# Norms split over neighbouring stages, and the layer 2 convolution of a unit in three pieces around scores and values

## The chip, the cores and the metric

One Trainium2 chip, a program on 8 of its cores. There are four images; image i is computed by cores 2i and 2i + 1. Both compute all of layers 0 to 2 for the image, each of them half of layer 3's tokens. The cores exchange nothing. The metric is the device time of the slowest core in microseconds (us). The engines of a core are TensorE (PE, its weight loads PEld), VectorE (DVE), ScalarE (ACT), GpSimd (POOL) and SyncE (SP, which issues the DMAs).

## The reference

`x` has shape (4, 128, 32, 32) and goes through four layers; the shape stays. On the chip an image is a tile of 128 channels (partitions) by 1024 tokens (columns). In short:

```
# layer 0: deformable convolution, then MLP
xn = ln(x);  x1 = gelu(ln(depthwise3x3(xn)));  offset, m = x1 @ off_w, softmax(x1 @ mask_w)
x = x + dcnv3_core(xn @ inp_w, offset, m) @ out_w          # bilinear gather of 9 points x 16 groups
x = x + gelu(ln(x) @ mlp_w1 + b1) @ mlp_w2 + b2
# layer 1: attention over all 1024 tokens
x = gamma * softmax(q @ k + q @ pos) @ v + x
# layer 2: windows of 8 x 8, 8 heads; a 9 x 9 depthwise convolution ("gaze") of v is added
q, k, v = ln(x) @ qkv_w;  out = softmax(4 q k + bias) @ v + conv9x9(v)
x = x + out @ proj_w;  x = x + gelu(ln(x) @ fc1 + b1) @ fc2 + b2
# layer 3: queries of all tokens, keys and values of 4 x 4 and 8 x 8 patches
x = x + concat(branch1, branch2) @ wo;  x = x + gelu(ln(x) @ w1 + b1) @ w2 + b2
```

`ln` is over the 128 channels: `(x - mean) / sqrt(var + eps) * g + b`.

## The kernel before, in words

The program is a row of stages. Each is a `Phase` with one `nc.Block()`: inside a block every engine has its own list of instructions and the engines wait for one another by semaphores; at the end of a block all engines meet. In order: `conv_layer` (layer 0, tag `l0`), `norm_mlp` (`l0m`), `global_projections` and `global_attention` (layer 1, `l1p`, `l1a`), `window_qkv` and `window_attention` (layer 2, `l2q`, `l2a`), `norm_mlp` (`l2m`), `patches_and_queries`, `patch_keys_values`, `patch_attention` (layer 3, `l3f`, `l3kv`, `l3a`), `norm_mlp` (`l3m`). Ahead of `l0m` and of `l2m` stands a block of its own in which only SyncE does something (`fetch`, L1966): it issues the load of the convolution's bands (6 MB) or of layer 3's patch weights (5 MB).

**The norm** (`LayerNorm`) works on chunks of 512 columns, two per image (in layer 3's second half 256 columns, also two). Its steps for a chunk: `centre` (TensorE multiplies by I - 1/C, two passes in f32), `square` (ScalarE), `variance` (TensorE, one product per 128 tokens), `gains` (ScalarE: centred times g), `root` (ScalarE, Sqrt), `inverse` (VectorE), `spreads` (TensorE brings 1/std back to all channels, one product per 128 tokens), `scale` (VectorE), and the shift by b. All of it stands at the start of the stage that uses it: first both chunks' centres, then both variances, then both spreads.

**The MLP** (`norm_mlp`) splits each f32 operand into a high and a low fp32r part and adds three products (`three_products`, L322 to L324). Four hidden pieces m per chunk n: `rise(n, m)` on TensorE, Gelu on ScalarE (L391), high part (L402) and low part (L406) of the hidden piece on VectorE, `fall(n, m)` on TensorE; `add(n)` (L411) on VectorE. ScalarE needs another table for Sqrt than for Gelu or Exp (`ph.table`, L202).

**The end of layer 0:** behind the main loop TensorE turns the last tile's result (L684) and projects it (L688); VectorE copies between (L885) and adds to `x` (L890). The first half of `x` has been complete for long by then.

**Layer 1's attention** (`global_attention`) goes over 8 tiles of 128 queries; values are taken two tiles at a time (`values(g, i)`), and `residual(g)` adds 256 columns to `x`.

**Layer 2's attention** (`window_attention`) goes over 8 units of two windows. For a unit u: `scores(u)` (TensorE, 16 small products), `before_exp(u)` (VectorE: bias, largest, subtract), `exponentials(u)` (ScalarE), `after_exp(u)` (VectorE: sum, reciprocal), `normalize(u)` (GpSimd), `flips(u)` (TensorE), `evacuate(u)` (ScalarE), `values(u)` (TensorE), `keep(u)` (ScalarE). The convolution runs between: first the image of v is turned in batches of four columns (`turn_columns`, evacuated in turn by ScalarE and VectorE through two PSUM places), then 32 quads of channels are convolved, each by 24 products of 32 columns (L1400), `DONE` saying how many are done ahead of which unit. Behind it the result is turned (`turn_conv`), copied, and projected (`project_conv`, `project_mixed`). The order on TensorE is written out by hand:

```python
for u in range(UNITS):
    mid = DONE[u] + (DONE[u + 1] - DONE[u]) // 2
    if u + 2 < UNITS:
        scores(u + 2)
    convolve(DONE[u], mid)
    if u == UNITS - 2:
        turn_conv()
    flips(u)
    convolve(mid, DONE[u + 1])
    if u == UNITS - 1:
        project_conv()
        project_mixed(range(0, NW // 2))
    values(u)
```

## Time and profile before

| what | value |
|---|---|
| median of 3 runs | 672.1 us (671.85 to 674.85) |
| profiled execution | 673.53 us |
| its slowest core (core 2), span | 672.0 us |
| spans of the eight cores | 663.6 to 672.0 us |
| TensorE, VectorE, ScalarE, GpSimd busy in core 2 | 578.2, 475.9, 368.5, 371.4 us |

The span runs from the first to the last instruction of a core; the execution's own time holds 1.5 us more around it. Busy time is a sum over the whole span and says nothing of a single stage; the sections below go by stages. "L402" is line 402 of the kernel.

### The profile page before, as it was taken

How to read it: one execution, taken by the hardware profiler on the slowest of the kernel's cores; microseconds unless marked ns; L12 is line 12 of the kernel's file. 1: busy time of each engine (PE TensorE's matmuls, PEld its weight loads, DVE VectorE, ACT ScalarE, POOL GpSimd, SP SyncE). 2: the span in 40 equal slices, each digit the busy share in tenths (PEclk: the TensorE clock that was granted, in tenths of full speed). 3: DMA queues.
4: the chain of work that ended last, by engine and by line, in shares of the span. 5: the costliest groups of instructions: out<-in, count | busy, mean ns of one | idle time of the engine just before them, and what ended most of it. 6: DMA issues, size and time to landing. Idle time of an engine off the chain costs nothing. (4 is left out here: it accounts for less than half of the span.)

```text
span 672.0 us, 15355 instructions; the slowest of 8 cores (663.6 to 672.0 us)
## 1 busy us (share of the span) xinstructions
PE 578.2 (86%) x5574; PEld 517.5 (77%) x5574; DVE 475.9 (71%) x663; ACT 368.5 (55%) x502; POOL 371.4 (55%) x226
## 2 busy tenths in 40 slices
PE   6868989999999999999999996976976666887566
PEld 5548978999999999999999995745763455565356
DVE  1867999999999998888888875464745553162544
ACT  3475566568755775667656742636647233353245
POOL 2139989999999999999999970002011121001120
PEclk9969999999999999999999997687999596777797
DMA  8100000000000000000000001900000000440000
GB/s 250 42 0 1 2 2 1 1 2 1 3 1 1 1 3 1 2 1 2 2 2 1 2 2 47 329 0 1 1 16 1 2 4 3 156 157 1 2 1 17
DMA packets 2521, 17.95 MB, mean 27 GB/s; under 512 B 784, under 2 KB 1168, under 8 KB 1936
## 3 DMA queue, kind: packets, MB, share of 16 engines
q1 hardware_dynamic: 2448, 16.97, 7.8%
q8 instruction: 47, 0.77, 0.5%
q14 instruction: 26, 0.21, 0.1%
HBM read 16.70 MB, written 0.26 MB: 25 GB/s over the span
## 5 line engine op out<-in xcount | busy, mean ns | idle before, releaser
L675 PE MATMUL l_banks<-l_vs,l_wgt_t 128*128 128x88 f32 x2304 | 345.8, 259 | 4.5 <-DVE l_picked L901 4.2
L675 PEld LDWEIGHTS l_banks<-l_vs,l_wgt_t 128*128 128x128 f32 x2304 | 343.5, 191 | 6.3 <-issue 6.2
L806 POOL TENSOR_TENSOR l_wgt<-l_hx,l_hy 128x1024 f32<-128x1024 f32 x144 | 310.3, 2174 | 21.5 <-PE l_banks L657 17.1
L657 PE MATMUL l_banks<-cst,l_wgt 128*128 128x128 f32 x1152 | 311.8, 273 | 1.9 <-POOL l_wgt L806 1.9
L750 ACT ACTIVATE l_wgt_t<-l_banks 128x1024 f32<-128x1024 f32 x144 | 147.5, 1025 | 121.7 <-PE l_banks L675 118.4
L657 PEld LDWEIGHTS l_banks<-cst,l_wgt 128*128 128x128 f32 x1152 | 202.7, 176 | 3.0 <-issue 3.0
L901 DVE TENSOR_TENSOR l_picked<-l_banks,l_pick 128x704 f32<-128x704 f32 x144 | 127.2, 884 | 33.5 <-PE l_banks L675 32.6
L907 DVE TENSOR_REDUCE l_core<-l_picked 128x8 f32<-128x792 f32 x128 | 123.4, 965 | 0.0
L873 DVE TENSOR_TENSOR l_hx<-l_om,cst 128x1152 f32<-128x1152 f32 x32 | 50.0, 1566 | 0.0
L732 ACT ACTIVATE l_hx<-l_hx 128x1152 f32<-128x1152 f32 x32 | 37.1, 1160 | 9.4 <-DVE l_hx L873 9.4
L737 ACT ACTIVATE l_hx<-l_hx 128x1152 f32<-128x1152 f32 x32 | 37.0, 1156 | 0.2
L1355 POOL TENSOR_TENSOR l2a_prob<-l2a_prob,l2a_stat 128x512 f32<-128x512 f32 x8 | 8.3, 1044 | 44.0 <-DVE l2a_stat L1486 44.0
L202 ACT ACT_TABLE_LOAD x11 | 14.1, 1283 | 31.9 <-PEq L1962 12.9
L1034 POOL TENSOR_TENSOR l_q_low<-l1p_q,l_q_high 128x512 fp32r<-128x512 f32 x2 | 2.5, 1267 | 51.4 <-ACT l_q_high L1028 51.4
L1667 POOL MEMSET l3f_raw<- 128x128 f32 x1 | 0.2, 205 | 41.0 <-POOLq L191 41.0
L789 POOL TENSOR_TENSOR l_hd<-l_om,cst 128x288 f32<-128x288 f32 x16 | 12.5, 782 | 18.2 <-DVE l_om L475 18.2
L1258 POOL MEMSET l_image<- 128x128 f32 (+1 forms) x2 | 0.5, 260 | 38.0 <-POOLq L1074 38.0
L798 POOL TENSOR_TENSOR l_hy<-l_hd,l_om 128x288 f32<-128x288 f32 x16 | 13.8, 861 | 7.5 <-ACT l_om L494 7.5
L1400 PEld LDWEIGHTS l2a_work<-l2a_turned,bands 128*32 128x32 f32 x768 | 10.0, 131 | 10.1 <-issue 10.1
L1400 PE MATMUL l2a_work<-l2a_turned,bands 128*32 128x32 f32 x768 | 12.0, 219 | 6.4 <-issue 5.7
L878 DVE TENSOR_TENSOR l_pick<-l_strip,cst 128x792 f32<-128x792 f32 x16 | 17.2, 1078 | 0.0
L1525 ACT ACTIVATE l2a_prob_t<-l2a_flip 128x512 f32<-128x512 f32 x8 | 4.8, 597 | 21.4 <-PE l2a_flip L1410 21.4
(328 smaller groups left out, 808.5 us busy)
## 6 DMA issues: line engine op xcount, KB each, us to landing
bands<-in_bands SPq DMA_DIRECT2D x1, 6144.0 KB, 22.5
conv<-in_conv SPq DMA_DIRECT2D x1, 4096.0 KB, 18.9
late<-in_late SPq DMA_DIRECT2D x1, 2496.0 KB, 15.0
conv<-in_conv SPq DMA_DIRECT2D x1, 1024.0 KB, 6.7
cst<-in_cst SPq DMA_DIRECT2D x1, 876.5 KB, 9.7
x<-in_x SPq DMA_DIRECT2D x2, 256.0 KB, 4.4
early<-in_early SPq DMA_DIRECT2D x1, 344.0 KB, 5.4
rows<-in_rows SPq DMA_DIRECT2D x1, 344.0 KB, 7.0
```

The lines of the kernel that those rows point to most:

```text
L202: act.activation(self.sb(f"table_{func.name}", [P, 1])[:, :], of, func)
L657: last = pe.transpose(flip[n % 2][:, p, :], wgt[:, n % 3, p].rearrange("t r x -> t (r x)"), const(cst, "ident"))
L675: last = pe.matmul(val[n % 2][:, p, 0:SC], wgt_t[:, n % 2, p, :], vs[:, g].rearrange("p c k -> p (c k)"), start=True, stop=True)
L732: act.activation(d, d, ACT.Abs).then_inc(abs_ready, 1)
L737: act.activation(d, d, ACT.Relu, scale=-1.0, bias=1.0).then_inc(hx_ready, 1)
L750: act.activation(wgt_t[:, n % 2], flip[n % 2], ACT.Copy).then_inc(evacuated, 1)
L806: pool.tensor_tensor(wgt[:, n % 3], hx[:, i % 2, u * UP:(u + 1) * UP, :].unsqueeze(2).broadcast_to([P, UP, STRIP, W]), hy[:, i % 2, u * UP ...
L873: dve.tensor_tensor(hx[:, i % 2, at:at + PP], points(om, i, 0, at, PP).unsqueeze(2).broadcast_to([P, PP, W]), const(cst, "iota_x").unsquee ...
L878: dve.tensor_tensor(pick[:, i % 2], points(located.strip, i, 0).unsqueeze(2).broadcast_to([P, HPT, NS]), const(cst, "iota_s").unsqueeze(1) ...
L901: dve.tensor_tensor(picked[:, u * UP:(u + 1) * UP], val[s][:, :, 0:SC].rearrange("p m (c k) -> p m c k", k=NS), pick[:, i % 2, u * UP:(u + ...
L907: dve.tensor_reduce(core[:, i // 2, at:at + GC], picked[:, g * PT:(g + 1) * PT].rearrange("p n c k -> p c n k"), AX.XY, ALU.add).then_inc( ...
L1400: last = pe.matmul(work[i * QUADRANT:(i + 1) * QUADRANT, n // HALF, n % HALF * W:(n % HALF + 1) * W], taps[:, n, a, i, :], turned[:, n * J ...
```

## The change

1. `LayerNorm` takes the PSUM places of its chunks one by one. A new class `NextNorm` holds a norm in two parts: `first` is done for the first half of the columns at the end of the stage before, `second` in the stage that uses it. This is so for layer 0's MLP, layer 2's projections, layer 2's MLP and layer 3's MLP. For layer 2's MLP the halves are image columns 0 to 15 and 16 to 31, since these are complete in this order.
2. `norm_mlp` begins with the high and low part of the first half; the second half's norm stands between its first products. The shift is taken into the low part by one operation, so one ScalarE operation per chunk goes.
3. The two lone `fetch` blocks go; the loads are issued by SyncE within the block of the MLP.
4. `window_attention`: four PSUM places for turned columns instead of two, 9 batches instead of 10 (GpSimd clears the last four columns), GpSimd masks all keys ahead of its first normalization, 8 quads ahead of the first unit, scores three units ahead and after the flips, the rest of a unit's quads in three pieces, and turning and projecting of the convolution one unit earlier.

```diff
+class NextNorm:
+    def first(self, ph, cen, spread):
+        return LayerNorm(ph, [(cen, spread)], lambda n: self.part(self.x, 0), lambda n: self.scaled[:, 0:self.size], self.gain, self.shift, self.cst, size=self.size, tag="next_")
+    def second(self, ph, cen, spread, scaled):
+        return LayerNorm(ph, [(cen, spread)], lambda n: self.part(self.x, 1), lambda n: scaled[:, :], self.gain, self.shift, self.cst, size=self.size)
...
@@ norm_mlp, TensorE @@
-                norm.on_pe(pe)
+                norm.centre(pe, 0)
...
+                pe.wait_ge(x_low, 1)
+                rise(0, 0)
+                norm.variance(pe, 0)
+                rise(0, 1)
+                norm.spreads(pe, 0)
+                rise(0, 2)
+                rise(0, 3)
+                pe.wait_ge(x_low, 2)
+                for m in range(MT):
+                    rise(1, m)
+                    fall(0, m)
+                for m in range(MT):
+                    fall(1, m)
@@ norm_mlp, ScalarE @@
-                norm.on_act(act)
+                high_x(0)
+                norm.square(act, 0)
+                norm.gains(act, 0)
+                norm.root(act, 0)
                 ph.table(act, ACT.Gelu, const(cst, "ident", 0, 1))
+                gelu(0, 0)
+                gelu(0, 1)
+                act.wait_ge(norm.scaled, 1)
+                high_x(1)
@@ norm_mlp, VectorE @@
-                    dve.tensor_tensor(xs[1][:, n, :], xn[:, n, :], xs[0][:, n, :], ALU.subtract).then_inc(x_low, 1)
+                    dve.scalar_tensor_tensor(xs[1][:, n, :], normed[n], ahead.shift, xs[0][:, n, :], ALU.add, ALU.subtract).then_inc(x_low, 1)
...
+                low_x(0)
+                norm.inverse(dve, 0)
+                norm.scale(dve, 0)
+                hidden(0, 0)
+                low_x(1)
@@ conv_layer, end of TensorE, ScalarE, VectorE @@
+                pe.wait_ge(added, CH // TILE)
+                nextnorm.centre(pe, 0)
+                nextnorm.variance(pe, 0)
                 pe.wait_ge(picked_ready, units)
                 flip_core(NT - 1, 0)
+                nextnorm.spreads(pe, 0)
                 project_core(NT - 1, 1)
...
+                ph.table(act, ACT.Sqrt, const(cst, "ident", 0, 1))
+                nextnorm.square(act, 0)
+                nextnorm.gains(act, 0)
+                nextnorm.root(act, 0)
...
+                nextnorm.inverse(dve, 0)
                 keep_core(NT - 1, 0)
+                nextnorm.scale(dve, 0)
                 add_core(NT - 1, 1)
@@ global_attention, TensorE @@
                     flips(n, 1)
+                    if n == NT - 1:
+                        pe.wait_ge(exp_ready, NT - 1)
+                        pe.wait_ge(out_read, NG // 2)
+                        nextnorm.centre(pe, 0)
...
+                nextnorm.variance(pe, 0)
+                values(NG - 1, 0)
+                nextnorm.spreads(pe, 0)
+                values(NG - 1, 1)
@@ window_qkv, TensorE @@
+                norm.centre(pe, 0)
+                pe.wait_ge(shifted, 1)
+                project(0, 0)
+                norm.variance(pe, 0)
+                project(0, 1)
+                norm.spreads(pe, 0)
+                project(0, 2)
+                pe.wait_ge(shifted, 2)
@@ window_attention @@
-    BATCHES = XI // JX
-    DONE = (0, 5, 11, 17, 23, 28, 32, 32, 32)
+    BATCHES = (PAD + W) // JX
+    DONE = (0, 8, 13, 18, 23, 28, 32)
...
+        landing = [work[:, 0], work[:, 1], flip.rearrange("p h m -> p (h m)"), out_ps.rearrange("p a n -> p (a n)")]
...
+                scores(2)
+                convolve(DONE[0], DONE[1])
                 for u in range(UNITS):
+                    parts = (DONE + (QUADS, QUADS, QUADS))[u + 1:u + 3]
+                    third = -(-(parts[1] - parts[0]) // 3)
+                    flips(u)
+                    convolve(parts[0], parts[0] + third)
+                    if u + 3 < UNITS:
+                        scores(u + 3)
+                    convolve(parts[0] + third, parts[0] + 2 * third)
+                    if u == len(DONE) - 2:
                         turn_conv()
+                    elif u == len(DONE) - 1:
                         project_conv()
+                    elif u == len(DONE):
                         project_mixed(range(0, NW // 2))
                     values(u)
+                    convolve(parts[0] + 2 * third, parts[1])
+                pe.wait_ge(added, NW // 2)
+                nextnorm.centre(pe, 0)
                 pe.wait_ge(out_read, UNITS)
                 project_mixed(range(NW // 2, NW))
+                nextnorm.variance(pe, 0)
+                nextnorm.spreads(pe, 0)
@@ patch_attention, end of TensorE @@
+                pe.wait_ge(added, HNT // 2)
+                pe.wait_ge(less_max, 2 * (HNT - 1))
+                nextnorm.centre(pe, 0)
                 projection(HNT - 2)
                 attend(HNT - 1)
+                nextnorm.variance(pe, 0)
                 projection(HNT - 1)
+                nextnorm.spreads(pe, 0)
@@ program @@
-            fetch(nc, [(taps[:, :, :, :, :].rearrange("p n a q y -> p (n a q y)"), bands_in)], bands_loaded)
+            fetched = [(taps[:, :, :, :, :].rearrange("p n a q y -> p (n a q y)"), bands_in)]
```

## Rows read from the trace of the kernel before

**Rows 1.** Span and mean granted clock of the slowest core.
```profile
core 2: 672.0 us, clock 0.915
```

**Rows 2.** Windows of core 2: stretch, length, busy time (instructions) by engine, clock, DMA.
```profile
20.00:411.00 391.00, 375.06 (x3566) 363.22 (x3564) 346.38 (x405) 243.57 (x271) 334.85 (x176) 0.99 0.01 2
...
416.44:428.57 12.13, 10.58 (x36) 8.19 (x36) 2.33 (x5) 7.63 (x13) 0.00 (x0) 0.50 0.98 324
...
416.44:443.79 27.35, 23.96 (x84) 18.20 (x84) 12.94 (x24) 13.86 (x22) 0.00 (x0) 0.71 0.68 231
...
498.41:511.91 13.50, 11.15 (x48) 6.52 (x48) 4.67 (x12) 10.32 (x22) 3.39 (x5) 1.00 0.07 20
...
512.21:531.55 19.34, 11.44 (x104) 8.53 (x105) 11.54 (x16) 9.39 (x13) 0.61 (x1) 0.72 0.01 2
...
531.55:560.80 29.25, 21.18 (x952) 16.43 (x952) 17.81 (x32) 9.29 (x18) 10.10 (x12) 0.79 0.02 4
...
560.80:578.09 17.29, 12.69 (x104) 8.20 (x104) 3.42 (x7) 4.16 (x8) 1.11 (x2) 0.67 0.00 1
...
579.58:607.72 28.14, 24.41 (x84) 18.51 (x84) 13.03 (x24) 13.85 (x22) 0.00 (x0) 0.71 0.57 187
...
653.93:669.89 15.96, 12.29 (x68) 10.85 (x68) 8.01 (x24) 10.06 (x22) 0.00 (x0) 0.79 0.03 10
```

**Rows 3.** Timeline, end of layer 0: start, duration, instruction [idle before, releaser].
```profile
406.22 3.93 PE L675 MATMUL l_banks<-l_vs,l_wgt_t 128*128 128x88 f32 x34
...
411.13 1.85 DVE L907 TENSOR_REDUCE l_core<-l_picked 128x8 f32<-128x792 f32 x2
...
415.06 0.35 DVE L890 SCALAR_TENSOR_TENSOR x<-l_banks,vecs,x 128x128 f32<-128x128 f32 x1 [1.02 <-PE l_banks L688]
...
416.44 1.28 ACT L202 ACT_TABLE_LOAD   x1 [8.74 <-PEq L1962]
```

**Rows 4.** Timeline, layer 0's MLP, VectorE: first high part and last addition.
```profile
431.11 0.43 DVE L402 CAST l0m_hid_high<-l0m_hid 128x512 fp32r<-128x512 f32 x1 [1.03 <-ACT l0m_hid L391]
...
443.04 0.75 DVE L411 SCALAR_TENSOR_TENSOR x<-l0m_banks,vecs,x 128x512 f32<-128x512 f32 x1 [1.19 <-PE l0m_banks L324]
```

**Rows 5.** Timeline, end of layer 1's attention and layer 2's norm and projections.
```profile
494.43 0.36 PE L322 MATMUL l1a_out<-l1a_prob_t_high,l1a_v_low 128*128 128x256 f32 x1 [0.47 <-DVE l1a_prob_t_low L1140]
...
497.64 0.48 DVE L1145 SCALAR_TENSOR_TENSOR x<-l1a_out,vecs,x 128x256 f32<-128x256 f32 x1 [3.10 <-PE l1a_out L324]
...
502.32 2.03 PE L248 MATMUL l2q_banks<-cst,l2q_rstd 128*128 128x128 f32 x16
...
505.21 5.39 PE L1271 MATMUL l2q_banks<-l_xn,late 128*128 128x512 f32 x12 [0.86 <-ACT l_xn L267]
```

**Rows 6.** Timeline of TensorE in the unit loop, and the queue on the page.
```profile
539.16 0.67 PE L1400 MATMUL l2a_work<-l2a_turned,bands 128*32 128x32 f32 x53 [0.30 <-issue]
...
542.77 0.46 PE L1400 MATMUL l2a_work<-l2a_turned,bands 128*32 128x32 f32 x31 [1.65 <-issue]
...
558.41 0.54 PE L1400 MATMUL l2a_work<-l2a_turned,bands 128*32 128x32 f32 x20 [1.78 <-issue]
...
q8 instruction: 47, 0.77, 0.5%
```

**Rows 7.** Timeline, VectorE ahead of layer 2's convolution.
```profile
523.11 0.69 DVE L1475 TENSOR_TENSOR l2a_prob<-l2a_banks,l_bias 128x512 f32<-128x512 f32 x1 [2.07 <-PE l2a_banks L1380]
...
530.28 1.15 DVE L1490 COPY l2a_turned<-l2a_work 128x512 f32<-128x512 f32 x1 [1.34 <-PE l2a_work L1389]
```

**Rows 8.** Timeline, tail of layer 2's attention.
```profile
565.25 0.69 DVE L1507 COPY l2a_conv_t<-l2a_work 128x512 f32<-128x512 f32 x1 [5.57 <-PE l2a_work L1426]
...
575.04 0.37 ACT L1531 ACTIVATE l2a_mixed<-l2a_out,vecs 128x128 f32<-128x128 f32 x1 [4.93 <-PE l2a_out L1420]
```

**Rows 9.** Timeline, VectorE within one unit: its first and last instruction.
```profile
540.87 0.69 DVE L1475 TENSOR_TENSOR l2a_prob<-l2a_banks,l_bias 128x512 f32<-128x512 f32 x1 [0.59 <-PE l2a_banks L1380]
...
543.85 0.20 DVE L1486 RECIPROCAL l2a_stat<-l2a_stat 128x8 f32<-128x8 f32 x1
```

More of the change, by code:

```diff
@@ L330, in norm_mlp, with halves_by_column @@
+def halves_by_column(t, n):
+    return t[:, :].rearrange("c (y a u) -> c a y u", a=2, u=W // 2)[:, n]
+def norm_mlp(nc, tag, ahead, w1, b1, w2, b2, vecs, cst, split, result=None, fetched=None):
+    size, x, part = ahead.size, ahead.x, ahead.part
     with Phase(nc, tag) as ph:
         banks = ph.ps("banks", [P, 8, CH])
-        xn = ph.sb("xn", [P, count, size])
-        scaled = ph.sb("scaled", [P, count, size])
-        norm = LayerNorm(ph, banks, count, chunks(x, size), lambda n: scaled[:, n, :], column(vecs, g), column(vecs, b), cst, size=size)
@@ L335, in norm_mlp @@
-        xs = [ph.sb(f"x_{part}", [P, count, size], F32R) for part in ("high", "low")]
-        hid = ph.sb("hid", [P, count, MT, size])
-        hs = [ph.sb(f"hid_{part}", [P, count, MT, size], F32R) for part in ("high", "low")]
+        scaled = ph.sb("scaled", [P, size])
+        norm = ahead.second(ph, banks[:, 1, 0:size], banks[:, 3, 0:size], scaled)
+        normed = [ahead.scaled[:, 0:size], scaled[:, :]]
+        xs = [ph.sb(f"x_{part}", [P, 2, size], F32R) for part in ("high", "low")]
+        hid = ph.sb("hid", [P, 2, MT, size])
```

273 lines of the change are left out of this document (152 added, 121 removed).

## The prediction

> **What bounds the kernel now.** I read the spans of the cores first: the slowest, core 2, spans 672.0 us [rows 1], the whole execution took 673.53 us, and the median of the runs is 672.1. My sum is made against 673.53, so 1.4 us come off at the end. Then I cut the span at the borders of the stages with the view of windows [rows 2]. From 20 to 411 us layer 0 runs with TensorE busy 375 of 391 us at a granted clock of 0.99; the change leaves this loop alone. All that it touches lies in the 260 us behind it, where no engine is full. Three things are to be seen there.
>
> First, the norms. An MLP stage begins with a norm over both chunks: 12.13 us of the 27.35 us of layer 0's MLP stage pass before its first product, at clock 0.50, so 1.2 GHz [rows 2]. Only then does the chain "product, Gelu, high part, low part, product" start: first high part at 431.11, last addition ends 443.79, so 12.7 us [rows 4]. Layer 2's MLP takes 28.14, layer 3's (half the columns) 15.96 [rows 2].
>
> Second, the borders. Attention of layer 1 ends at 498.12 and the next block starts at 498.41: 0.3 us. Layer 0 ends at 415.41 and its MLP starts at 416.44: 1.0 us; layer 2's attention ends at 578.09, its MLP starts at 579.58: 1.5 us [rows 2, 3, 5]. The two dear borders are those with a block of SyncE alone between them.
>
> Third, layer 2's attention (65.9 us), in three pieces [rows 2]: 19.34 us until the convolution starts, 29.25 us until its last product, 17.29 us of tail. In the middle piece the unit loop looks as if it waited for scores, but the timeline of TensorE shows gaps put down to "issue", in the midst of runs of 32-column products. They open after equal counts: from the restart at 542.77 to the next gap there are 31 + 4 + 72 + 16 + 2 = 125 products, in the others 125 to 127, whatever the products are. From the restart at 539.16 to that at 558.41 there are six, so five periods of 3.85 us [rows 6]. 126 products with their weight loads are 252 instructions; the profile's page counts 47 packets of together 0.77 MB in an instruction queue [rows 6], 16 KB in each, 65 bytes for each of 252 instructions. So I read them as the arrival of code: 3.85 us per 126 products. The check: 952 products lie in the middle piece, 952 / 126 x 3.85 = 29.1 us, measured 29.25. The middle piece is bound by its number of instructions, not by its order.
>
> **The change, part by part.**
>
> *A. Layer 0 into its MLP.* Layer 0 now centres, squares and scales the first chunk in its tail. TensorE stands idle from 410.15 (end of the last run) to the last sums of VectorE, 412.98 [rows 3]: centre (two passes of 5.39 / 12 = 0.45: 0.9) and variance (about half of 2.03: 1.0) [rows 5] lie in this hole, the table load of 1.28 behind ScalarE's last evacuation too. The spreads (1.0, or 1.9 at 1.2 GHz) go ahead of the last projection, and the scaling (0.7) ahead of the last addition: +0.5 to +1.5, I take +0.9. The border loses the lone block: 1.03 - 0.29 = -0.75. It hid nothing but the issue of the big load, which now starts in the MLP's own block and is needed a stage later (layer 2's convolution; for the other one layer 3).
> In the MLP the first chunk needs only its high and its low part, and the second chunk's norm runs between the first products. The first Gelu waits for centre 0.9 to 1.9, product 0.7 to 1.3, variance 1.0 to 1.7, root 0.3, table 1.5, hand-offs 0.9; with its own 0.7 the first high part comes 6.0 to 8.3 us after the start; I take 7.2. From there to the end 12.7 us as before plus the second chunk's low part on VectorE (0.75), less some 0.5 of waits: 12.9. Together 20.1 against 27.35: -7.25. A: 0.9 - 0.75 - 7.25 = **-7.1** (-5 to -9).
>
> *B. Layer 1 into the projections of layer 2.* Here there is almost no hole: TensorE idles 0.47 us [rows 5]. Centre, variance and spreads (2.9 us at 2.4 GHz) go into its row, and the variance waits for ScalarE's table load (1.5) and square: +2.65 on attention's end. The projection block keeps 6 products (5.39), centre, variance, spreads of one chunk (2.9) and one wait for the second shift (0.8), then the window copies: 10.3 against 13.50 [rows 2], -3.2. B: **-0.55** (-1.8 to +0.8).
>
> *C. Layer 2's attention.* Four landing places instead of two, and one batch less: VectorE's row until the convolution is two times 2.3 us (bias, largest, subtract), four copies of 1.15 instead of five [rows 7, 9], one sum and reciprocal. Before, it waited in between, 2.07 us at once for scores [rows 7]; now its row is nearly closed and the convolution starts about 15.8 us after the block's start instead of 19.34: -3.5. The masks moved ahead on GpSimd (six of 0.6 us) end long before its first normalization; the clearing of the edge goes with them.
> The middle piece then holds 768 convolution products, 5 x 4 flips, 5 x 16 scores and 4 x 16 values, 932 instead of 952: 932 / 126 x 3.85 = 28.5 us, less 0.9 for code that is already there at its start (0 to 3.85): 27.6. The last product comes at 43.4 instead of 48.6: -5.2 with the earlier start in it (-4.3 to -8). That scores are issued before values shortens a chain which is not the longest.
> Tail: VectorE's copy of the turned convolution waited 5.57 us before, with the last unit's sum behind it [rows 8]. Now turning comes a unit earlier. From the last convolution product: scale and sums of units 6 and 7 (3.2 + 0.7 + 0.9 us), GpSimd 1.1, projection of the convolution, flips, values: I come to 12 us until the last result is kept, against 575.41 - 560.80 = 14.6 [rows 8]: -2.6 (-1.7 to -3.7). C: **-7.8** (-5 to -11).
>
> *D. Its border with the MLP.* Behind the last kept result before: 2.7 us. Now centre 0.9 to 1.9, the last projections 2.0, variance, root, reciprocal, spreads, scaling, one behind the other: 5.9 to 8.5, so +4.2 in the middle. The border: 1.49 - 0.29 = -1.2. The MLP: 20.3 against 28.14, -7.8. D: **-4.8** (-2.5 to -7.5).
>
> *E. Layer 3.* Of half size; the norm's parts lie beside two short chains: +1.15 in attention, and 13.1 against 15.96 in the MLP, whose chain from the first high part stays: **-1.65** (-0.5 to -3).
>
> Sum: -7.1 - 0.55 - 7.8 - 4.8 - 1.65 = **-21.9**. 673.5 - 21.9 = 651.6 for the profiled execution, less 1.4: **650.3 us**. The bounds are not all met at once; the forecast alone I give 644 to 657.
>
> The Trainium skill ("Runtime: NRT & Kernel Launch", section "Instruction fetch mechanics") says that code comes in blocks of 16 KB, 256 instructions, fetched while the current one runs, and that crossing a border is mostly hidden. The trace agrees with the block's size (125 to 127 products between gaps [rows 6]) and not with the hiding (gaps of up to 1.78 us there). By the rule the order of the loop would decide, and the result is rival 1.
>
> **Rivals.**
>
> 1. *The middle piece goes at VectorE's pace.* If the gaps aren't a rate but go away when scores come earlier, a unit costs VectorE's 540.87 to 544.05 = 3.2 us [rows 9] instead of 3.85 x 156 / 126 = 4.8 with five quads: 5 x 1.6 = 8 us more gained: 642.3. For it: VectorE waits for scores in the profile. Against it: the equal counts. Chance 0.12. This is what the Trainium skill's sentence, named above, would make of the time.
> 2. *The clock.* The MLPs and the two tails stay at 1.2 GHz as the norm does now (0.50 [rows 2]), since the new first stretch has small waits for the second chunk. Then each MLP is bound by TensorE at its end (+2.5 each in the large ones, +1), and tails by +1 each: 650.3 + 8 = 658.5. Chance 0.14.
> 3. *The table.* If ScalarE loads its table anew at each start (1.28 us [rows 3]) because the first operation there is no longer the one that loads it: four times, on the path: 655.4. Against it: layer 1's attention starts so and loads nothing. Chance 0.05.
> 4. *Slower.* The parts put into layer 1's attention tear holes before the densest stretches, and the clock falls to 1.2 GHz from there on through the projections and the convolution. The stage B and C stretches hold 11.2 + 11.4 + 21.2 + 12.7 = 56.5 us of busy TensorE [rows 2] at 0.67 to 1.00; if the part at full clock (some 35 us) doubles, +35 on the path, less the 21.9: 672.1 + 13 = 685. It decides from 22 us of loss on, two thirds of that. Against it: the clock was 1.00 in the projections even behind the waits. Chance 0.02.
> 5. *Nothing gained by the split*: the parts cost in the tails what they save behind; only C and borders stay: -9.8, 662.3. Chance 0.03.
>
> The forecast has 0.64. Range 641 to 659: it takes rivals 1, 2 and 3 and leaves out what is beyond. A measurement of this kernel tells apart about 0.5% (3.4 us). Faster by more than that: 0.96; within: 0.015; slower: 0.025 (rival 4 and what I can't name).
>
> **What would show it.** Right: each large MLP stage at 19 to 22 us with first high part 6 to 8 us in; borders without a lone block at 0.3 us; convolution start 15 to 17 us into layer 2's attention; gaps of "issue" still every 126 products, and the middle piece at 27 to 29 us; attention of layer 1 longer by 2 to 3 us. Wrong: a unit at 3.2 us (rival 1), granted clock near 0.5 through an MLP (2), an extra table load ahead of the first high part (3). The forecast fails most easily where I place TensorE's clock, and in the tail of layer 2.

## The result, and the profile after

The changed kernel took 663.86 us (median; 662.96 to 667.48), the kernel before 672.3 beside it: ratio 0.9862, 95% interval 0.9828 to 0.9896, so 9.3 us faster (7.0 to 11.6), where 21.9 were predicted. The profiled execution took 662.96 us; against the 673.53 of before that is 10.6 less. The times fall outside the predicted range. In some executions of any of these kernels four of the eight cores, or all, show a lower clock and the time is longer; the medians below include such executions, the ratios leave them out.

Spans and granted clocks of the slowest and the fastest core after [rows 1]:

```profile
core 0: 661.3 us, clock 0.916
...
core 3: 651.3 us, clock 0.926
```

The cores now lie 10 us apart, so one core doesn't tell the story. The table gives the mean over the eight cores of the time from the first TensorE product of a stage to that of the next (the border behind a stage is in it; the last column is the TensorE work of layer 3's MLP alone). Left out are the projections of layer 1 (10.0 us before, 9.4 after) and what layer 3 does ahead of its attention (19.6 and 19.5).

| kernel | layer 0's MLP | layer 1's attention | l2q | layer 2's attention | layer 2's MLP | layer 3's attention | its MLP |
|---|---|---|---|---|---|---|---|
| before | 27.5 | 42.5 | 14.1 | 66.4 | 30.0 | 23.8 | 15.6 |
| after | 24.3 | 45.6 | 13.7 | 59.1 | 26.4 | 25.3 | 14.6 |
| difference | -3.2 | +3.1 | -0.4 | -7.3 | -3.6 | +1.5 | -1.0 |

Layer 2's attention brings three fifths of the gain, which is 12.0 us on the mean of the cores. Each large MLP brings half of what was summed for it, and attention of layer 1 takes back what one of them brings. The windows of core 0 that answer to those of [rows 2] (first ten us of layer 0's MLP, the whole of it, l2q, layer 2's attention in three pieces with its border, layer 2's MLP):

```profile
415.84:425.88 10.04, 9.07 (x27) 6.79 (x28) 1.54 (x4) 5.99 (x9) 0.00 (x0) 0.50 0.90 304
415.84:438.95 23.11, 19.78 (x66) 14.32 (x66) 12.01 (x22) 10.63 (x16) 0.00 (x0) 0.73 0.80 272
495.95:511.29 15.34, 11.77 (x30) 6.36 (x30) 3.72 (x10) 8.57 (x19) 3.38 (x5) 0.78 0.06 18
511.29:526.42 15.13, 9.84 (x101) 7.96 (x102) 10.96 (x17) 9.05 (x13) 4.98 (x8) 0.74 0.00 1
526.42:554.65 28.23, 21.27 (x939) 16.84 (x943) 15.53 (x28) 7.80 (x15) 5.21 (x5) 0.72 0.02 4
554.65:573.50 18.85, 15.45 (x142) 10.66 (x141) 5.54 (x12) 7.73 (x15) 2.08 (x2) 0.81 0.01 2
573.50:596.49 22.99, 19.02 (x66) 13.81 (x66) 12.02 (x22) 10.63 (x16) 0.00 (x0) 0.79 0.58 228
```

The first row is the one to read: until the first high part TensorE is busy 9.07 of 10.04 us, at a granted clock of 0.50. Its work there runs at 1.2 GHz. What the other engines do in that stretch, ScalarE's timeline and three rows of VectorE's (answering to [rows 3, 4]):

```profile
415.84 1.28 ACT L422 ACT_TABLE_LOAD   x1 [3.72 <-PEq L647]
417.13 0.72 ACT L422 ACTIVATE l0m_x_high<-ahead,vecs 128x512 fp32r<-128x512 f32 x1
...
422.06 0.17 ACT L267 ACTIVATE l0m_std<-l0m_banks 128x4 f32<-128x4 f32 x1 [2.87 <-PE l0m_banks L247]
422.25 1.28 ACT L202 ACT_TABLE_LOAD   x1
```

```profile
425.27 0.69 DVE L283 TENSOR_TENSOR l0m_scaled<-l0m_scaled,l0m_banks 128x512 f32<-128x512 f32 x1 [2.75 <-PE l0m_banks L253]
425.88 0.42 DVE L450 CAST l0m_hid_high<-l0m_hid 128x512 fp32r<-128x512 f32 x1
...
438.20 0.75 DVE L458 SCALAR_TENSOR_TENSOR x<-l0m_banks,vecs,x 128x512 f32<-128x512 f32 x1 [1.30 <-PE l0m_banks L329]
```

A table load of 1.28 us stands ahead of the very first high part of x. The first high part of the hidden layer comes 10.04 us in, on all eight cores between 10.0 and 10.1, and behind it 13.07 us pass to the end of the last addition (12.9 to 13.1 on the eight cores).

The projections' block of layer 2 has two lengths: 12.0 to 12.1 us on cores 2, 3, 5 and 6, 15.0 to 15.4 on the other four. TensorE's rows of core 0, then those of core 2:

```profile
495.99 1.10 PE L242 MATMUL l2q_banks<-x,cst 128*128 128x512 f32 x2 [0.91 <-PEq L1135]
498.11 2.05 PE L1344 MATMUL l2q_banks<-l_xn,late 128*128 128x512 f32 x2 [1.03 <-ACT l_xn L1360]
```

```profile
496.06 1.10 PE L242 MATMUL l2q_banks<-x,cst 128*128 128x512 f32 x2 [0.91 <-PEq L1135]
498.18 1.10 PE L1344 MATMUL l2q_banks<-l_xn,late 128*128 128x512 f32 x2 [1.03 <-ACT l_xn L1360]
```

Up to the wait of 1.03 us the two cores are alike; behind it the same two passes take 2.05 on one and 1.10 on the other. The wait is for a shift that has a table load ahead of it, the second within 8 us (ScalarE, core 0):

```profile
488.07 1.28 ACT L202 ACT_TABLE_LOAD   x1
...
495.95 1.28 ACT L1360 ACT_TABLE_LOAD   x1 [4.46 <-PEq L1135]
```

In layer 2's attention the gaps of TensorE put down to "issue" are still there [rows 6], 3.9 to 4.2 us apart (core 0):

```profile
542.02 0.62 PE L1503 MATMUL l2a_work<-l2a_turned,bands 128*32 128x32 f32 x48 [1.13 <-issue]
545.90 0.26 PE L1523 MATMUL l2a_out<-l2a_prob_t,l_vh 128*32 128x64 f32 x1 [1.82 <-issue]
550.09 0.33 PE L1503 MATMUL l2a_work<-l2a_turned,bands 128*32 128x32 f32 x16 [0.56 <-issue]
553.96 0.62 PE L1503 MATMUL l2a_work<-l2a_turned,bands 128*32 128x32 f32 x47 [1.22 <-issue]
```

Means over the cores of the three pieces: 19.6, 28.4, 18.4 us before; 14.9, 26.4, 17.8 after (the last with the new norm part and the border).

### The profile page after: what moved, and what is told of

It is laid out like the page before. It is cut to its first block and busy times, and to the rows that moved or that the text cites. A ratio compares the mean times of both kernels' runs of the same rounds, so it can differ in the third digit from the quotient of the medians.

```text
span 661.3 us, 15316 instructions; the slowest of 8 cores (651.3 to 661.3 us)
## 1 busy us (share of the span) xinstructions
PE 577.4 (87%) x5570; PEld 516.7 (78%) x5570; DVE 472.4 (71%) x662; ACT 367.3 (56%) x500; POOL 370.5 (56%) x227
## 5 line engine op out<-in xcount | busy, mean ns | idle before, releaser
L202 ACT ACT_TABLE_LOAD x11 | 14.1, 1283 | 13.0 <-PEq L191 6.4
L856 POOL TENSOR_TENSOR l_hy<-l_hd,l_om 128x288 f32<-128x288 f32 x16 | 13.8, 859 | 7.5 <-ACT l_om L543 7.5
L936 DVE TENSOR_TENSOR l_pick<-l_strip,cst 128x792 f32<-128x792 f32 x16 | 17.8, 1114 | 0.0
L1157 PE MATMUL l1a_flip<-cst,l1a_prob 128*128 128x128 f32 x64 | 10.3, 288 | 6.2 <-DVE l1a_prob_t_low L1207 3.4
## 6 DMA issues: line engine op xcount, KB each, us to landing
conv<-in_conv SPq DMA_DIRECT2D x1, 4096.0 KB, 16.2
late<-in_late SPq DMA_DIRECT2D x1, 2496.0 KB, 14.9
```

Source lines behind the costliest of these rows:

```text
L202: act.activation(self.sb(f"table_{func.name}", [P, 1])[:, :], of, func)
L936: dve.tensor_tensor(pick[:, i % 2], points(located.strip, i, 0).unsqueeze(2).broadcast_to([P, HPT, NS]), const(cst, "iota_s").unsqueeze(1) ...
```

## The experiments

Each ratio is to the kernel before, timed beside it; microseconds saved are (1 - ratio) x 672.1. The changed kernel saves 9.3. The intervals are 1.2 to 2.3 us to either side, so a difference of 2 or 3 us between two kernels is to be read from the stages as well.

### The parts by themselves

**window_only**: the kernel before with the new `window_attention`, without the norm part in it.

```diff
-def window_attention(...):                    # as before
+def window_attention(...):                    # as in the change, no NextNorm
```

> The kernel before with the new attention of layer 2 alone (four landing places, one batch less, scores ahead of values, the convolution in three pieces); every norm and both lone blocks of SyncE stay as before. Theory 'the attention carries the gain': the new stage measured 59.1 us against 66.4 on the mean over the cores, and some 2 us of what it holds are the norm's parts less the border, so this change alone takes 9 to 10 us: 662 to 663.5. Rival, the sum as predicted: 7.8 us, 664.5, with the rest of the gain in the norms. If it were the norms that carried the gain, this kernel would stand above 667.

Measured: 662.14 us, ratio 0.9865 (0.9846 to 0.9883), 9.1 us saved. Layer 2's attention takes 56.2 us on the mean instead of 66.4 (pieces of 14.8, 26.3 and 15.2). This part alone is as fast as the whole change.

**norms_only**: the changed kernel with the old order in `window_attention`, norm part kept.

```diff
-    DONE = (0, 8, 13, 18, 23, 28, 32)
+    DONE = (0, 5, 11, 17, 23, 28, 32, 32, 32)    # and the rest of the order before
```

> The changed kernel with the old attention of layer 2 (its norm parts kept in the tail): only the norms in two parts and the two borders. Theory 'the norms gain next to nothing': the stages of the changed kernel add up to -3.5 (layer 0's MLP) +0.9 (tail) +3.3 (attention of layer 1) -0.5 (projections of layer 2) +2.2 (tail of layer 2 less its border) -3.9 (layer 2's MLP) +1.4 -0.8 (layer 3), about -1: 669 to 672. Rival, the sum as predicted: 21.9 - 7.8 = 14.1 us off, 658.

Measured: 671.59 us, ratio 0.9981 (0.9962 to 1.0), 1.3 us saved. The theory that the norms gain next to nothing holds; the 14.1 us that the sum had for them and the borders are not there.

**borders_only**: the kernel before without the two lone blocks.

```diff
-            fetch(nc, [(taps..., bands_in)], bands_loaded)
-            norm_mlp(nc, "l0m", ...)
+            norm_mlp(nc, "l0m", ..., fetched=([(taps..., bands_in)], bands_loaded))
```

> The kernel before, with only the two lone blocks of SyncE gone (their loads are issued in the block of the MLP behind). As predicted for the borders: 0.75 + 1.2 = 2 us off, 670.3. Rival: nothing, since the launch of the next block waits for the same engines anyway, 672.3. Second rival: slower, if the load now stands ahead of something in the MLP.

Measured: 667.0 us, ratio 0.9936 (0.9914 to 0.9957), 4.3 us saved (2.9 to 5.8), twice what was summed. The stages show where the rest is: layer 2's MLP takes 26.4 to 27.9 us on the eight cores, where before it took 28.0 to 31.2. With the shorter border its norm runs mostly at full clock. Layer 0's MLP shows nothing of the kind: its norm ran at 0.50 on six cores here (first high part at 14.7 us) and on four before. Core 3, from the start of the MLP's block to the first high part:

```profile
575.99:586.17 10.18, 7.74 (x42) 5.96 (x43) 3.12 (x6) 8.78 (x15) 0.00 (x0) 0.93 0.79 261
```

The whole norm of both chunks has its first high part 10.18 us in, at clock 0.93; the norm in two parts has it 10.0 in, at 0.50. Both kernels are without the lone blocks, so norms_only less borders_only, 0.9981 against 0.9936, says that the two-part norm as such cost 3.0 us (1.1 to 5.0).

**no_l1a**: the changed kernel with attention of layer 1 and the norm of layer 2's projections as before.

```diff
-                        nextnorm.centre(pe, 0)
...
-                nextnorm.variance(pe, 0)
                 values(NG - 1, 0)
-                nextnorm.spreads(pe, 0)
                 values(NG - 1, 1)
```

> The changed kernel with layer 2's first norm whole again in the projections' block and attention of layer 1 as before. Theory: that part of the change costs, +3.3 us in attention of layer 1 against -1.7 on four cores and +1 on the four whose TensorE stands at 1.2 GHz in the projections; without it 2 to 4 us less than the changed kernel: 660 to 662. Rival, the sum as predicted: it gained 0.55, so 664.4.

Measured: 658.61 us, ratio 0.9812 (0.9789 to 0.9835), 12.6 us saved, 3.4 more than with that part (by the intervals 0.6 to 6.1). The two stages concerned take 56.9 us on the mean instead of 59.3, so 2.3 of it are seen there. The part is a loss, not the gain of 0.55 of the sum.

**borders_window**: the kernel before with both parts that gained.

```diff
-def window_attention(...):                    # as before
+def window_attention(...):                    # as in window_only
-            fetch(nc, ...)                    # as in borders_only
```

> The kernel before with the two parts that gained by themselves: no lone blocks (-5.3 measured alone) and the new attention of layer 2 (-10.1 measured alone); every norm whole, as before. If they add up: 657 (656 to 658.5), faster than the changed kernel by 7 and than the one without the part in layer 1 by 1.5. Rival: the borders' gain was one of clock in layer 2's tail and MLP that the new attention brings too; then 660 to 662.

Measured: 659.01 us, ratio 0.9812 (0.9787 to 0.9838), 12.6 us saved; 9.1 + 4.3 = 13.4 if they added up in full. Two edits that leave every norm alone beat the changed kernel by 3.4 us. The expectation of 657 took differences of medians; by the ratios it was 658.7.

### What holds the two-part norm up

**warm**: TensorE kept at work in the holes, by products whose results nobody reads: 3 and 3 in layer 0's tail, 4 in its MLP, the same around layer 2's MLP (3, 4 and 4), and 4 in layer 3's.

```diff
+def fill(pe, out, cst, count):
+    for _ in range(count):
+        pe.matmul(out, const(cst, "ident"), const(cst, "centre"), start=True, stop=True)
...
                 norm.centre(pe, 0)
+                fill(pe, banks[:, 7, 0:P], cst, 4)
```

> The changed kernel with TensorE kept at work in the holes around the two large MLPs: products of 128 x 128 whose results nobody reads, 3 behind the centring in layer 0's tail, 3 behind its last product, 3 and 4 in the same holes of layer 2's tail, 4 behind the centring in each MLP. Nothing else is changed. Theory 'the clock took the gain' (rival 2 of the prediction): the holes before the block let the clock fall to 1.2 GHz, at which each MLP's first ten us run (variance 1.70 instead of 0.96, spreads 1.91 instead of 1.0, three products 1.8 instead of 1.0); with it at 2.4 the first high part comes 2 to 3 us earlier in each: 658 to 660. Rival 'table and chain': the clock isn't what the chain waits for, and the products only cost: 664 to 666. In between if the clock stays low in spite of them: then the granted clock of the rows shows it.

Measured: 658.06 us, ratio 0.9789 (0.9771 to 0.9808), 14.2 us saved, 4.9 more than the changed kernel. Core 0, the first ten us of layer 0's MLP, and its first high part:

```profile
414.70:424.70 10.00, 7.50 (x41) 5.74 (x42) 4.03 (x8) 7.65 (x12) 0.00 (x0) 1.00 0.99 344
```

```profile
422.00 0.42 DVE L457 CAST l0m_hid_high<-l0m_hid 128x512 fp32r<-128x512 f32 x1
```

The clock is 1.00 where it was 0.50, and the first high part comes 7.3 us in (five cores; 8.2 to 8.3 on three, at 0.80 to 0.82) instead of 10.0. With 41 instructions instead of 27 in the stretch TensorE is busy for less time, 7.50 instead of 9.07 us. So the low clock costs what rival 2 said it might, though not where it said: behind the first high part the MLP takes 12.9 us here and 12.9 to 13.1 in the changed kernel, and all of the gain lies ahead of it. The clock had fallen before the MLP began. The last eight instructions of the norm part in layer 0's tail, in the changed kernel and in warm (core 0 of each):

```profile
412.54 1.95 PE L253 MATMUL l_banks<-cst,l_next_rstd 128*128 128x128 f32 x8 [0.17 <-DVE l_next_rstd L277]
```

```profile
412.24 1.13 PE L253 MATMUL l_banks<-cst,l_next_rstd 128*128 128x128 f32 x8 [0.17 <-DVE l_next_rstd L277]
```

Which of the places it is that holds the clock was not tried one by one.

**shift_on_vector**: the first high part of x by VectorE.

```diff
-                high_x(0)
+                ph.table(act, ACT.Sqrt, const(cst, "ident", 0, 1))
...
+                dve.tensor_scalar(xs[0][:, 0, :], normed[0], ahead.shift, None, ALU.add).then_inc(x_high, 1)
                 low_x(0)
```

> The changed kernel with the high part of the first chunk made by VectorE in all three MLPs, and ScalarE's table load at the block's start by itself. Theory 'the table load at each block's start lies on the path' (rival 3): the first three products start at the centring's end (2.05 us in, not 3.0), and the first high part comes 0.9 to 1.0 us earlier in each large MLP, 0.5 in the small one: 661.5. Rival: the chain is set by what follows (variance, spreads at 1.2 GHz, VectorE), and nothing moves: 664.

Measured: 658.19 us, ratio 0.9795 (0.9778 to 0.9812), 13.8 us saved, 4.5 more than the changed kernel where 2.5 were expected. Core 0, VectorE's first high part of x stands beside the table load now:

```profile
415.33 1.28 ACT L202 ACT_TABLE_LOAD   x1 [3.81 <-PEq L648]
415.38 0.48 DVE L460 TENSOR_SCALAR l0m_x_high<-ahead,vecs 128x512 fp32r<-128x512 f32 x1 [0.33 <-PEq L648]
```

In layer 0's MLP the cores divide: first high part of the hidden layer at 8.6 to 8.8 us on four, 6.7 to 6.8 on the other four. The first is the 1.3 us of the table load, at a clock of 0.50 to 0.56 up to there. The second has part of the clock back as well, 0.75 or 0.76; that this comes of TensorE's wait for x being gone fits, but isn't shown, since the other four have lost the same wait. Rival 3's mechanism is shown.

**hidden_first**: VectorE's order.

```diff
                 norm.inverse(dve, 0)
-                norm.scale(dve, 0)
                 hidden(0, 0)
+                norm.scale(dve, 0)
```

> The changed kernel with VectorE's two parts of the first Gelu result ahead of the scaling of the second chunk in the three MLPs. Theory 'VectorE's work behind the first Gelu sets the end, not the place of the first high part': the first high part comes 0.9 to 1.0 us earlier (9.1 instead of 10.0 into layer 0's MLP), but the scaling (0.69) and the wait before it now lie behind it: 0.3 us per large MLP, 663.3. Rival, as the prediction's sum took it (first high part plus 12.9): 1 us per large MLP, 661.9. Second rival: slower, as the second chunk's shift comes later and TensorE waits for it.

Measured: 662.62 us in the profiled execution, ratio 0.9866 (0.9841 to 0.9890), against 0.9862. The first high part comes at 8.6 instead of 10.0 us, and the stage takes 24.4 us instead of 24.3. So it isn't the place of the first high part alone that sets the end: scaling and low part of the second chunk have to go through VectorE, and what is moved behind costs there what it saved (the stage's length shows that it costs; where was not looked for). The sum's "first high part plus 12.9" holds where everything ahead of it comes earlier (14.3 with the border behind it, in the changed kernel and in warm), not where work is moved past it (15.8 here).

**l2q_warm**: four such products in the hole of the projections' block. Each is two instructions in the rows, so four are x8.

```diff
                 norm.centre(pe, 0)
+                fill(pe, out[1][1][:, 0:P], cst, 4)
                 pe.wait_ge(shifted, 1)
```

> The changed kernel with four products of 128 x 128 whose results nobody reads behind the centring in the projections' block of layer 2, where TensorE waits 1.03 us for ScalarE's table load and shift. Theory 'the clock decides between 12.1 and 15.4 us for this block': in the changed kernel's trace four cores have each; with the hole filled all eight stand near 12.1 and the slowest core gains up to 3: 661 to 662.5. Rival: the clock had fallen for what lies before the block, and the same cores, or as many, keep 15.4: 664.

Measured: 660.79 us, ratio 0.9833 (0.9814 to 0.9853), 11.2 us saved, 1.9 more than the changed kernel, which by itself is within the intervals. The block decides: all eight cores take 12.0 to 12.1 us. Core 0:

```profile
496.58 1.05 PE L335 MATMUL l2q_banks<-cst 128*128 128x128 f32 x8
497.77 1.10 PE L1350 MATMUL l2q_banks<-l_xn,late 128*128 128x512 f32 x2
```

### What bounds the middle piece of layer 2's attention

**half_columns**, **half_products**: `convolve` with half of each product's columns, or with products left out. Both leave part of the convolution out. `XGROUPS` is 3, so the second edit keeps the values 0 and 2 of `a` and leaves out a third of the convolution's instructions, 256 of 768, and not the half that its expectation has; 676 of 932 remain in the piece.

```diff
-    ... turned[:, n * JX + i, a * JX:a * JX + W], ...
+    ... turned[:, n * JX + i, a * JX:a * JX + W // 2], ...      # half_columns
-    for a in range(XGROUPS):
+    for a in range(0, XGROUPS, 2):                              # half_products
```

> The changed kernel with every product of layer 2's convolution over 16 columns instead of 32: half of the convolution's output is left out, the count of instructions stays. Theory 'code arrival bounds the middle piece': from the convolution's start to its last product 27 to 28.5 us as before, with gaps put down to issue every 125 to 127 products. Rival 'TensorE's own work or the units' chain': the 768 products take half of their columns' time, at least 3 us less, 25 or below, and gaps of issue vanish.

> The changed kernel with every second product of layer 2's convolution left out (384 of 768), 32 columns each as before; the output of the convolution lacks them. Theory 'code arrival': 548 products remain in the middle piece, 548 / 126 x 3.9 = 17 us, or the units' own chain (3.2 us each, six of them, 19 us) where that is longer: 16 to 20 us instead of 25.6 to 28.0. Rival 'the units' chain bounds it already': 25 or more.

Measured (one execution each): half of the columns, 25.6 to 26.2 us on the eight cores, mean 25.9 against 26.4 in the changed kernel. In half_products, 18.4 to 19.1, mean 18.7. TensorE's gaps in half_columns, core 0:

```profile
541.98 0.59 PE L1503 MATMUL l2a_work<-l2a_turned,bands 128*32 128x16 f32 x48 [0.68 <-issue]
545.30 0.22 PE L1523 MATMUL l2a_out<-l2a_prob_t,l_vh 128*32 128x64 f32 x1 [1.27 <-issue]
548.90 0.32 PE L1503 MATMUL l2a_work<-l2a_turned,bands 128*32 128x16 f32 x16 [1.21 <-issue]
552.77 0.59 PE L1503 MATMUL l2a_work<-l2a_turned,bands 128*32 128x16 f32 x47 [1.26 <-issue]
```

They stand before the same instructions as in the changed kernel, 3.3 to 3.9 us apart: half of the columns in each product shortens the piece by 2%. In half_products 27% fewer instructions shorten it by 29%, but another wait has taken over there. The gaps put down to issue have fallen from 6.8 us to 1.2 on the mean of the cores, and TensorE waits 5.0 us for others (2.4 in the changed kernel), for GpSimd's normalized probabilities above all. Core 0:

```profile
536.15 0.63 PE L1513 MATMUL l2a_flip<-cst,l2a_prob 128*128 128x128 f32 x4 [0.49 <-POOL l2a_prob L1455]
...
539.67 0.63 PE L1513 MATMUL l2a_flip<-cst,l2a_prob 128*128 128x128 f32 x4 [1.25 <-POOL l2a_prob L1455]
...
542.82 0.63 PE L1513 MATMUL l2a_flip<-cst,l2a_prob 128*128 128x128 f32 x4 [0.88 <-POOL l2a_prob L1455]
```

It reached the units' own pace (six units at 3.2 us [rows 9] are 19). So at 932 instructions their number bounds the piece and not their columns, as predicted. That the gaps are code that arrives late is argued from their equal counts and was not tested: half_columns leaves TensorE's busy time as it was (19.5 us for 19.7), so it can't tell late code from a cost of each instruction with a stall every 126. Nor is 3.85 us per 126 a fixed rate: the periods are 3.3 to 3.9 us in half_columns and 3.9 to 4.2 in the changed kernel (core 0). The 25.9 us was below the 27 to 28.5 expected, but so is the changed kernel's own mean, 26.4; the expectation had taken core 0's 28.

### The cures together, and the split at a held clock

**best**: no_l1a, warm and shift_on_vector in one.

```diff
-                high_x(0)
+                dve.tensor_scalar(xs[0][:, 0, :], normed[0], ahead.shift, None, ALU.add).then_inc(x_high, 1)
...
+                fill(pe, banks[:, 7, 0:P], cst, 4)
...
-                nextnorm.centre(pe, 0)                      # in global_attention
```

> The changed kernel with three edits that gained by themselves: layer 2's first norm whole again and attention of layer 1 as before (-5), the products that keep TensorE at work around the two large MLPs (-6), and the high part of the first chunk on VectorE (-6). The last two overlap, since both moved the clock in the MLPs: with the clock at 2.4 in both, 20.5 us from the start of layer 0's MLP to the next stage instead of 24.3, 22.5 for layer 2's instead of 26.4: 661 - 5 - 8 = 650 (648 to 653). Rival: they don't add, since the same microseconds are bought twice, 655 to 658.

Measured: 651.52 us, ratio 0.9694 (0.9667 to 0.9722), 20.6 us saved. The first high part comes 6.0 to 6.1 us in on all cores. With it the four cases of the first high part are complete: 10.0 as changed, 8.6 to 8.8 without the table load on the path, 7.3 at full clock, 6.0 with both. So the clock costs 2.7 us and the load 1.3, each nearly the same with and without the other. With both gone layer 0's MLP takes 20.3 us with its border; the prediction had 20.1 without one.

**whole_held**: borders_window and products in the holes of the whole norm.

```diff
+                fill(pe, banks[:, 7, 0:P], cst, 2)          # behind both centres
...
+                fill(pe, banks[:, 7, 0:P], cst, 8)          # behind both spreads
```

> The kernel before with the new attention of layer 2 and no lone blocks, every norm whole, and TensorE kept at work in the holes of each MLP's norm (2 products of 128 x 128 behind the centring, 8 behind the spreads) and of the two tails ahead of them (8, 2 and 3 in layer 0, 3 in layer 2). It is the counterpart of the kernel called best, in which the norms are in two parts. Theory 'at a held clock the split is worth the norm's length': the first high part at 10.2 us in each large MLP, as the whole norm has at 2.4 GHz, so layer 0's MLP at 10.2 + 14 = 24 to 25.5 and layer 2's at 25.5: 1.5 to 2.5 us less than without the products, 657; the kernel called best (651.5) then owes the split 5 us. Rival: the split is worth nothing even so, and all came from the clock: 652 to 653.

Measured: 648.51 us, ratio 0.9642 (0.9620 to 0.9663), 24.1 us saved. The theory fell; the rival was the nearer one, and the kernel is faster than either had it. Core 0, the first ten us of layer 0's MLP:

```profile
415.16:425.26 10.10, 9.57 (x64) 8.20 (x65) 3.11 (x6) 8.90 (x16) 0.00 (x0) 1.00 1.01 384
```

The first high part is where it was expected, at 10.1, but the MLP takes 23.1 us with its border, not 24 to 25.5. From the first high part to the last addition 11.8 us are left, at a clock of 1.00 on all cores; in the kernel before, whose norm is whole too, it is 12.7 to 13.3 at 0.85 to 0.96. With the norm in two parts it is 12.9 at 1.00 (best): there the second chunk costs 1.2 us behind the first high part.

**held_l1a**: best with the part in attention of layer 1 put back, first shift in the projections' block on VectorE, three products in its hole.

```diff
-                shift(0, ahead.scaled[:, :])
+                dve.tensor_scalar(xn[:, 0:CH], ahead.scaled[:, :], ahead.shift, None, ALU.add).then_inc(shifted, 1)
...
+                fill(pe, out[1][1][:, 0:P], cst, 3)
```

> The kernel called best with the part in attention of layer 1 put back, and the same two cures in the projections' block: the first chunk's shift on VectorE, three products in the hole behind the centring. Theory: the block then takes 12.1 - 1.0 = 11.1 us on all cores, against 14.1 whole, and attention of layer 1 has 3.0 more: nothing, 651.5. Rival: the sum as predicted, half a microsecond to 1 us gained (650.5 to 651). Second rival: it costs 3 to 5 as between the changed kernel and the one without the part, 655.

Measured: 648.0 us, ratio 0.9647 (0.9623 to 0.9671), 23.7 us saved. The projections' block takes 11.5 us on all cores, against 14.1 in best; attention of layer 1 takes 45.4 against 42.4. These two cancel, as the theory had it, though the whole is 3.2 us faster than best: 2.5 us of that are the middle piece of layer 2's attention, 24.6 us on the mean against 27.1 with the same 932 instructions. Core 0 of best, then of held_l1a:

```profile
519.06:547.18 28.12, 20.09 (x936) 15.99 (x939) 14.25 (x26) 7.97 (x15) 5.22 (x5) 0.76 0.02 4
```

```profile
516.14:540.62 24.48, 18.89 (x936) 15.45 (x939) 14.26 (x26) 8.20 (x15) 5.21 (x5) 0.80 0.02 4
```

The clock has a part in it: TensorE is busy for 1.2 us less here at 0.80 instead of 0.76, and on the mean of the cores for 1.6 us less at 0.86 instead of 0.74.

Those two kernels, whole_held and held_l1a side by side, give the worth of the split at full clock (means over the cores, us):

| kernel | layer 0's MLP | layer 1's attention | l2q | layer 2's attention | layer 2's MLP | layer 3's attention | its MLP | sum |
|---|---|---|---|---|---|---|---|---|
| whole norms (whole_held) | 23.1 | 42.9 | 14.2 | 54.3 | 24.9 | 24.0 | 14.9 | 198.3 |
| in two parts (held_l1a) | 20.3 | 45.4 | 11.5 | 57.8 | 22.4 | 25.1 | 13.3 | 195.8 |

What is saved behind each border (2.8, 2.7, 2.5, 1.6) is paid for the most part ahead of three of the four (2.5, 3.5, 1.1); only layer 0's tail had a hole for it. In these two executions 2.5 us are left on the mean of the cores, 0.5 of them in a middle piece that differs for another reason; over all the executions that the ratios rest on it is 0.9 us (644.4 and 643.5). In the time of the slowest core no difference is seen: 0.9642 and 0.9647, each known to 1.5 us.

## Why the prediction was wrong

**The step that failed** is in A, and again in D: "I take 7.2" for the first high part of an MLP, from 6.0 to 8.3. It came at 10.0. I had left out the table load at the block's start (1.3, by shift_on_vector and best) and had put the products between the two levels of the clock where all of them ran at 1.2 GHz (2.7, by warm). With neither on the path it is 6.0, the lower end. The rest of the step, 12.9 to the end, held at 13.07, but by two misses that cancel: it took 12.7 at a mixed clock for the whole norm, where 11.8 is what full clock gives, and 0.25 for the second chunk, where it is 1.2 (whole_held and best).

**The base of the step** was one core. I took both large MLPs from core 2, where they are among the longest (28.6 and 31.1 us with their borders). The eight cores had 26.1 to 29.1 and 28.0 to 31.2. Four of them reached the first high part of layer 0's MLP at 11.8 to 11.9 us instead of 14.6 to 14.7 [rows 4], so for them even a perfect 7.2 saved 4.6, not 7.5. Mean saved: 3.2 and 3.6 for A's and D's MLP, where 7.25 and 7.8 stood.

**B** (-0.55) was a loss: 2.3 us by the stages of no_l1a, 3.4 by its ratio. Attention of layer 1 got longer by 3.1 on the mean, near the 2.65 of the sum. The block behind it took 12.1 or 15.3 with its border, not 10.6: a table load again, and behind its hole the clock, which l2q_warm gave back on all cores.

**C** (-7.8) was too small: 9.1 saved alone. Start of the convolution at 14.9 on the mean (15.8 predicted); middle piece 26.4 from 28.4, so 2.0 for the 1.65 of the sum; tail 3.2 shorter by window_only (border included) for 2.6. That the piece goes by the count of instructions and not by their columns is borne out by half_columns. The size of that term is partly luck: eleven kernels with the same 932 instructions have means of 24.6 to 27.4 us, a wider spread than the gain that it forecast. Rival 1 is out for 932 instructions; its pace is reached at 676. The Trainium skill's rule ("Runtime: NRT & Kernel Launch", section "Instruction fetch mechanics") that crossing a block of 256 instructions is mostly hidden does not fit what the runs show, if the gaps are code as their counts suggest: gaps of up to 1.82 us, which stood before the same instructions with half of the columns.

**D's border and tail**: window_only against the changed kernel, 56.2 and 59.1 us, gives +2.9 for the norm part and the shorter border in it; the sum had +4.2 - 1.2 = +3.0. **The borders** alone saved 4.3, not 2: without the lone block the norm of layer 2's MLP ran mostly at the higher clock; that of layer 0's did not.

**E** (-1.65) missed too, and the runs have no experiment of its own for it: layer 3's attention got 1.5 longer (1.15 predicted), and its MLP, to be 2.9 shorter, is 1.0 shorter on the mean. Six cores take 14.1 us of TensorE work there; two take 16.0 and 16.2, with a clock of 0.68 and 0.66 behind the first high part instead of 0.91 to 0.97.

**The rivals.** Number 3 came true; of number 2 the clock did, but not its path (it had TensorE at 1.2 GHz bind the end of each MLP; what grew was the stretch ahead of the first high part); and so did most of number 5. I had priced 2 and 3 as alternatives, 8.2 and 5.1 us (the 8.2 is a slip for 8.0; the sum's other slips are 0.1 or less); together they give 650.3 + 13.3 = 663.6, and 663.86 was measured. That this is so near is luck, since B and E lost what the sum had them gain, and C and the borders gained more than it had. Nor are the two independent: a wait for a table is a hole for TensorE. The range had no place for both. Rival 3's chance of 0.05 rested on a false reading: "layer 1's attention starts so and loads nothing". It does load, 1.28 us at 455.51, before its first activation (ScalarE of core 2 in the kernel before):

```profile
455.51 1.28 ACT L1184 ACT_TABLE_LOAD   x1 [1.72 <-PEq L1008]
```

The Trainium skill ("ScalarE activation tables: per-element evaluation and per-set limits", section "Table sets in the compiler and the runtime") says that the compiler places table loads per block. The traces agree: one at the start of each of the nine blocks in which ScalarE works, from layer 0's MLP on (core 0, before and after), 1.28 us. That, seen ahead of the prediction, would have put the load into the sum, or at least given rival 3 far more than 0.05.

Number 5, that the parts cost in the tails what they save behind, had 662.3 and a chance of 0.03. norms_only, and whole_held beside held_l1a, show that this is nearly what the split is. Why it was underrated: the cost ahead of the borders was summed about right, but the saving behind them was taken from a norm of 12.13 us at 1.2 GHz [rows 2], and what the clock makes of that length was booked as the split's (at full clock the whole norm has its first high part at 10.1 us, not at 14.7).

Why the gain of the slowest core (10.7) is below the mean of the cores (12.0): core 0 after has the long form of the projections' block (15.34), the long middle piece (28.23) and the convolution's projection at 1.2 GHz. What makes the middle piece 24.6 to 27.4 us on the mean with the same 932 instructions in eleven kernels was not tried and stays open. The clock has a part: the two shortest, held_l1a and whole_held, have 0.86 and 0.81 there and TensorE busy for 18.4 and 19.0 us, the other nine 0.71 to 0.80 and 19.1 to 20.7. The rest lies in the gaps put down to issue, 5.7 to 7.3 us; how much code has arrived at the start would do it, but that is only argued.

## What to carry to other kernels

Before summing what a shorter chain saves, read the granted clock along it on every core: in a stretch of 10 us at 0.50 a few products in its holes were worth 2.7 us, and an edit that adds small waits ahead of dense work can give that back. Work moved over a border was paid for the most part ahead of it unless there was a hole; sum both sides before building it, and take the lengths at one clock. An activation that was first in a block had a table load of 1.28 us ahead of it, so what the other engines wait for first is better not on ScalarE.

## What the runs showed of the hardware

- TensorE's granted clock over the first ten us of layer 0's MLP was 1.00 (core 0 of warm) with 3 and 3 products of 128 x 128 in the tail ahead of it and 4 in its first hole, where the changed kernel has holes of 0.84, 0.96 and 0.93 us (core 0); without them it was 0.50 through 9.07 us of work in 10.04. Cores with the same program and the same rows up to a hole of 1.03 us came out of it at either level.
- ScalarE loaded a table, 1.28 us, at the first activation of each of nine blocks. In the changed kernel one is loaded for Sqrt at 488.07; the next block, which begins with a shift and uses Sqrt too, loads at 495.95 and then no more.
- Products of 32 or of 16 columns took nearly the same time where they run dense: 26.4 and 25.9 us for a piece of 932 instructions, 768 of them such products, and the gaps came at the same instructions.
